# Attention projections issued in two halves, with a pair of score tiles between them

### Which function is being tuned?

```python
def xattn(q, k, v, ...):                    # q = layernorm(x), k = v = ctx
    wq = (q @ wq_w.T + wq_b).reshape(b, t, H, DH)      # H = DH = 16
    wk = (k @ wk_w.T + wk_b).reshape(b, t, H, DH)
    wv = (v @ wv_w.T + wv_b).reshape(b, t, H, DH)
    scores = jnp.einsum('bthd,bshd->bhts', wq, wk) / jnp.sqrt(jnp.float32(DH))
    attn = jnp.einsum('bhts,bshd->bthd', softmax(scores, axis=-1), wv).reshape(b, t, d)
    return attn @ wo_w.T + wo_b
def ffn(x, router_w, w1, w2):
    probs = softmax(x @ router_w.T); topv, topi = top_k(probs, 2)
    cw = one_hot(topi) * (topv / topv.sum())           # weights of two experts
    return sum_e cw[:, e] * (gelu(x @ w1[e]) @ w2[e])
x = x + xattn(layernorm(x), ctx, ctx, ...)             # x: (8, 512, 256) f32
x = x + ffn(layernorm(x), router_w, w1, w2)
```

### What does the change do?

Each projection (qk_piece, v_piece, o_piece) can now be issued in two parts. The first part, which carries the waits, goes after the third pair of score tiles of the step; the second, which signals the semaphore, goes after the fourth pair, where the whole stood. In the query and key projections a half is one of the two terms of the sum, and skip_group_check is set, as other matmuls now stand within an accumulation group. The small pieces at a step's end keep their place behind it. The prologue and the output projection of the last batch use both halves at once, as before.

```diff
@@ -1064,26 +1064,33 @@
                     i_ = tr(M[1][:, P * tt:P * tt + P], xn[:, tt, P * c:P * c + P], ident[:])
                 i_.then_inc(S["xnT_ps"], 1)
 
-            def qk_piece(n, i, after, m=2):
-                if after is not None:
-                    pe.wait_ge(*after)
-                if i >= 2:
-                    pe.wait_ge(S["ct_in"], 16 * (n + 1))
-                else:
-                    pe.wait_ge(S["xnT_sb"], 2 * n + 2)
+            def qk_piece(n, i, after, m=2, halves=(0, 1)):
+
+                if 0 in halves:
+                    if after is not None:
+                        pe.wait_ge(*after)
+                    if i >= 2:
+                        pe.wait_ge(S["ct_in"], 16 * (n + 1))
+                    else:
+                        pe.wait_ge(S["xnT_sb"], 2 * n + 2)
                 w, src = ((wq, xnT), (wk, ct))[i // 2]
                 h = i % 2
-                for c in range(KC):
-                    i_ = mm(M[m][:], w[:, c, P * h:P * h + P], src[:, c, :], start=(c == 0), stop=(c == KC - 1))
-                i_.then_inc(S["qk_ps"], 1)
-
-            def v_piece(n, h, after, m=2):
-                pe.wait_ge(*after)
-                for q in range(2):
+                for c in halves:
+                    i_ = mm(M[m][:], w[:, c, P * h:P * h + P], src[:, c, :], start=(c == 0), stop=(c == KC - 1),
+                            skip_group_check=True)
+                if 1 in halves:
+                    i_.then_inc(S["qk_ps"], 1)
+
+            def v_piece(n, h, after, m=2, halves=(0, 1)):
+
+                if 0 in halves:
+                    pe.wait_ge(*after)
+                for q in halves:
                     t_ = 2 * h + q
                     for c in range(KC):
                         i_ = mm(rows_of(m)[:, q], ct[:, c, P * t_:P * t_ + P], wv[:, c, :], start=(c == 0), stop=(c == KC - 1))
-                i_.then_inc(S["v_ps"], 1)
+                if 1 in halves:
+                    i_.then_inc(S["v_ps"], 1)
 
             def max_piece(G, par, after):
                 pe.wait_ge(*after)
@@ -1104,14 +1111,17 @@
                     i_ = tr(M[1][:, P * tt:P * tt + P], attn[:, tt, P * c:P * c + P], ident[:])
                 i_.then_inc(S["attnT_ps"], 1)
 
-            def o_piece(t, h, after, m=2):
-                pe.wait_ge(*after)
-                pe.wait_ge(S["attnT_sb"], 2 * t + 2)
-                for q in range(2):
+            def o_piece(t, h, after, m=2, halves=(0, 1)):
+
+                if 0 in halves:
+                    pe.wait_ge(*after)
+                    pe.wait_ge(S["attnT_sb"], 2 * t + 2)
+                for q in halves:
                     t_ = 2 * h + q
                     for c in range(KC):
                         i_ = mm(rows_of(m)[:, q], attnT[:, c, P * t_:P * t_ + P], wo[:, c, :], start=(c == 0), stop=(c == KC - 1))
-                i_.then_inc(S["o_ps"], 1)
+                if 1 in halves:
+                    i_.then_inc(S["o_ps"], 1)
 
             def xn2T_piece(t, c, after):
                 pe.wait_ge(*after)
@@ -1213,28 +1223,31 @@
                     if s == 14:
                         pvt_piece(4 * b + 2, (S["attn_g"], 4 * b + 2))
 
-                def end(s):
+                def half(s, z):
+
                     if s in QK_STEPS and not last:
                         k = QK_STEPS.index(s)
                         after = ((S["v_sb"], 2 * b + 2), (S["r_s"], 4 * n + 1),
                                  (S["r_s"], 4 * n + 2) if first else (S["x1_s"], 2 * t + 2), (S["r_s"], 4 * n + 3))[k]
-                        qk_piece(n, ORDER[k], after)
+                        qk_piece(n, ORDER[k], after, halves=(z,))
+                    if s == 4 and not first:
+                        o_piece(t, 0, (S["v_sb"], 2 * b + 2) if last else (S["r_s"], 4 * n + 2), halves=(z,))
+                    if s == 5 and not first:
+                        o_piece(t, 1, (S["x1_s"], 2 * t + 1), halves=(z,))
+                    if s == 14 and not last:
+                        v_piece(n, 0, (S["r_s"], 4 * n + 4) if first else (S["lgT_sb"], t + 1), halves=(z,))
+                    if s == 15 and not last:
+                        v_piece(n, 1, (S["v_sb"], 2 * n + 1), halves=(z,))
+
+                def end(s):
                     if s == 3 and not first:
                         attnT_piece(t, 1, (S["attnT_sb"], 2 * t + 1))
-                    if s == 4 and not first:
-                        o_piece(t, 0, (S["v_sb"], 2 * b + 2) if last else (S["r_s"], 4 * n + 2))
-                    if s == 5 and not first:
-                        o_piece(t, 1, (S["x1_s"], 2 * t + 1))
                     if s == 9 and not first:
                         xn2T_piece(t, 1, (S["xn2T_sb"], 2 * t + 1))
                     if s == 10 and not first:
                         lg_piece(t, (S["neg"], 2 * (4 * b + 3) + 2))
-                    if s == 14 and not last:
-                        v_piece(n, 0, (S["r_s"], 4 * n + 4) if first else (S["lgT_sb"], t + 1))
                     if s == 14 and not first:
                         rank_piece(t, None if last else (S["neg"], 2 * (4 * b + 4) + 2))
-                    if s == 15 and not last:
-                        v_piece(n, 1, (S["v_sb"], 2 * n + 1))
 
                 for s in range(STEPS):
                     for j in range(4):
@@ -1245,6 +1258,8 @@
                             middle(s)
                             if not (first and s == 0):
                                 values(b, s - 1, first)
+                        if j >= 2:
+                            half(s, j - 2)
                     end(s)
 
 
```

### What does the profiler show before the change?

The page is one execution under the profiler, slowest core; times in us unless marked ns, Lnnn a source line. Parts: engine busy times, 40 slices in busy tenths (PEclk is TensorE's granted clock), DMA queues, the critical chain, the costliest instruction groups (busy, mean ns, idle before and its releaser), DMA issues.

```text
span 1138.5 us, 24426 instructions
## 1 busy us (share of the span) xinstructions
PE 991.0 (87%) x8084; PEld 594.9 (52%) x8085; DVE 774.0 (68%) x1726; ACT 506.5 (44%) x965; POOL 460.7 (40%) x321
## 2 busy tenths in 40 slices
PE   4799997997989989979979775399999999999996
PEld 2133432432423423424423222399888998998995
DVE  3787789888888888888887863455544555554553
ACT  3276674664664665655755561122222222222221
POOL 5017344554474374384284443223223232232232
PEclk9599998998997998989979896599999999999998
DMA  5745553753762753645546215324354343434332
GB/s 155 173 124 128 170 155 67 239 156 76 220 159 81 220 133 116 192 121 159 167 102 196 75 43 200 96 42 109 58 120 112 50 106 57 119 48 118 47 46 37
DMA packets 118472, 136.42 MB, mean 120 GB/s; under 512 B 30960, under 2 KB 108912, under 8 KB 115344
## 3 DMA queue, kind: packets, MB, share of 16 engines
q1 hardware_dynamic: 100928, 99.62, 32.8%
q0 software_dynamic: 14064, 34.51, 13.1%
q10 hardware_dynamic: 3424, 1.60, 0.5%
HBM read 83.05 MB, written 52.37 MB: 119 GB/s over the span
## 4 chain that ended last, share of the span: by engine, by line
PE 65%; DVE 16%; DMA 9%; ACT 4%; issue 3%; POOL 1%; SPq 1%; POOLq 0%; ACTq 0%; DVEq 0%
PE PV L1319 13%; PE A L1306 12%; PE PV L1179 10%; PE A L1158 9%; PE Bp L1167 7%; DVE mx L738 5%; PE M L1077 4%; DMA meta_in<-rows_d 4%; PE M L1113 3%; DMA out_rows<-pvs,meta_id 3%; DVE rt L788 2%; PE M L1085 2%; DVE rt L782 2%; ACT pT L622 2%; DMA qst<-mneg 1%
## 5 line engine op out<-in xcount | busy, mean ns | idle before, releaser
L738 DVE TENSOR_REDUCE mx<-A 128x1 f32<-128x512 f32 x512 | 336.3, 685 | 101.9 <-PE A L1158 99.1
L622 ACT ACTIVATE pT<-Bp 128x512 f32<-128x512 f32 x512 | 284.4, 597 | 216.0 <-PE Bp L1167 214.7
L1158 PE MATMUL A<-kst,qst 96*128 96x512 bf16 x512 | 213.1, 417 | 59.3 <-DVE mx L738 48.8
L483 POOL DMA_INDIRECT out_rows<-pvs,meta_id x68 | 113.9, 1675 | 289.4 <-DVE pvs L1041 276.9
L1167 PE MATMUL Bp<-qst,kst 98*128 98x512 bf16 x512 | 205.9, 404 | 8.8 <-DMA qst<-mneg 4.3
L1319 PE MATMUL PV<-whl,xnT 128*128 128x256 f16 x1632 | 192.5, 276 | 11.9 <-DVE xnT L1034 11.9
L683 ACT ACTIVATE xt<-A 128x512 f32<-128x512 f32 x136 | 81.2, 597 | 268.1 <-DVE xnT L1034 256.9
L1306 PE MATMUL A<-xT,whl 128*128 128x128 f16 x3264 | 195.9, 221 | 2.6 <-DVE xT L1024 1.8
L1306 PEld LDWEIGHTS A<-xT,whl 128*128 128x128 f16 x3264 | 189.7, 99 | 5.5 <-issue 3.2
L1158 PEld LDWEIGHTS A<-kst,qst 96*128 96x128 bf16 x512 | 50.2, 98 | 269.0 <-DVE mx L738 209.9
L1319 PEld LDWEIGHTS PV<-whl,xnT 128*128 128x128 f16 x1632 | 158.0, 99 | 31.7 <-DVE xnT L1034 13.2
(11 more groups left out here) (151 smaller groups left out, 980.4 us busy)
## 6 DMA issues: line engine op xcount, KB each, us to landing
wst<-in_w SPq DMA_DIRECT2D x16, 1024.0 KB, 8.0
wsp<-wsh SPq DMA_DIRECT2D x16, 1024.0 KB, 5.1
whl<-wsp POOLq DMA_DIRECT2D x8, 2048.0 KB, 9.3
xrow<-rows_d SPq DMA_DIRECT2D x71, 128.0 KB
scr_k<-parts SPq DMA_DIRECT2D x48, 128.0 KB
kst<-scr_k SPq DMA_DIRECT2D x32, 192.0 KB, 5.4
scr_q<-parts SPq DMA_DIRECT2D x48, 128.0 KB
qst<-scr_q SPq DMA_DIRECT2D x32, 192.0 KB, 5.6
```

What stands on the lines that cost most here:

```text
L483: pool.indirect_dma_start(out, bass.IndirectOffsetOnAxis(meta_id[:, 0:1], axis=0), ys, None, compute_op=ALU.add).then_inc(S["scat"], 16)
L622: nc.scalar.activation(pT[:, s % 2, j, :], Bp[:, j % 2, :], ACT.Exp).then_inc(S["exp"], 1)
L738: v.tensor_reduce(mx[:, (h // 4) % 2, h % 4, j:j + 1], A[:, j % 2, :], AX.X, ALU.max).then_inc(S["red"], 1)
L1158: mm(A[:, j % 2, :], qst[0:KS, g, h % 4, P * j:P * j + P], kst[0:KS, g, h % 4, :], start=True, stop=True).then_inc(S["a_done"], 1)
```

### How long did it take before?

| | |
|---|---|
| time, median of 3 runs | 1139.34 us (1135.49 to 1142.7) |
| profiled execution, its own time | 1140.12 us |
| its span | 1138.5 us |
| PE (TensorE matmul) busy | 991.0 us, 87% |
| DVE (VectorE) busy | 774.0 us, 68% |
| ACT (ScalarE) busy | 506.5 us, 44% |
| POOL (GpSimd) busy | 460.7 us, 40% |
| mean granted TensorE clock | 0.924 of full speed |

### What did the forecast say?

TensorE and VectorE were taken to bound the attention batches in turn; 7 x (0.6 + 0.3 + 0.1) + 6 x 0.7 = 11 us, taken as 9 after absorption, gave 1148 us, range 1138 to 1161.

### What happened to the run time?

About level: a run takes 0.42% more time than it did.

The changed kernel takes 1144.92 us (median of 20 runs, 1139.42 to 1148.42) against 1139.18 us for the kernel before, measured beside it (20 runs, 1134.95 to 1143.16). The ratio is 1.0042, interval 1.0028 to 1.0057: slower by 0.42%, or 4.8 us. (The two medians by themselves are 5.7 us apart, the two means 4.9; the interval runs from 3.2 to 6.5 us.) The profiled execution spans 1145.5 us.

What follows compares the result with a forecast made beforehand.

Steps and rivals of the forecast that it cites:

- Step 7: Reductions run on into the second normalisation and five more reductions without a pause: about 0.7 us later, in six batches.
- Step 3: Fourth tile ready 0.6 us later, on top of TensorE's 1.02 us wait for the normalisation, in seven batches.
- Step 1: A similar delay of the fourth tile, cushioned by only 0.36 us of idle time: about 0.3 left, in seven batches.
- Step 15: At the step's end 0.48 us of idle time cushions the delay: about 0.1 us left, in seven batches.
- gaps it did not follow: Unspecified gaps should absorb some of the summed 11 us, so 9 was taken.
- The other side: Smoother tile supply during projections shrinks the roughly 1 us waits at the normalisations: 7 x 1 us, so 1132 us.
- The feared fall of the clock: Longer waits could bring TensorE's clock down in steps where it is the bound: a larger loss, no size given.

### Why was the prediction right, and where its sum was off?

**Main cause.** The change makes the kernel 4.8 us slower (0.42%) because the fourth score tile of a step is now computed half a projection (0.86 us) later, while VectorE's long work of that step (a normalisation, or the placement of tokens) stands, in its fixed order, behind the reduction of just this tile. Before, the projection ran on TensorE while VectorE did that work. TensorE then waits: 0.59 us more per batch for the second normalisation behind step 7, 0.4 us behind the placement of tokens in step 15, 0.2 to 0.7 us for the first normalisation in step 3. That is 8.0 us over the attention stage, read by laying the two traces over each other at the value products of every step. The routing steps give 3.1 back and other steps 0.7, so that 4.2 are left. With the cuts only in steps 1, 3, 7 and 15 the whole loss was there (ratio 1.0044, interval 1.0026 to 1.0062); with the cuts only in steps 4, 5, 6 and 14 it was gone (1.0015, 0.9995 to 1.0035); with the cut in step 7 alone the trace had its 0.59 us and no other.

**The direction.** The prediction argued that TensorE has the same work, that no wait could be filled by a half, and that VectorE's end-of-step work slips. All of this held. Two halves take 1.72 us from start to start, as the whole did. With no cut at all but the whole projection ahead of the fourth tile the kernel took 1178.02 us against 1136.37: the place counts, not the cut. ScalarE's fourth exponential comes later in all eight steps with a cut, but only three of them lose, and these are the ones where VectorE normalises or places tokens at the end. (With the cuts in steps 4, 5, 6 and 14 alone a fourth shows: behind the statistics at the end of step 6 0.2 us per batch are lost in step 7, which the cut of step 7 hides when it is there.)

**The time.** 1148 us was forecast in a range of 1138 to 1161; it is 1144.92. Of the forecast terms:

- Step 7, 0.7 us in six batches, 4.2 in all: measured 0.59, 3.5 in all.
- Step 3, 0.6 us in seven batches, 4.2 in all: measured 0.7 in two and 0.2 in five, 2.2 in all. The delay was right, but it was taken to pass through whole. Before, VectorE's small operations ahead of the normalisation were themselves held up, one of them for 1.00 us, until the GpSimd operation beside it ended; that overlap is shorter when they start later. They took 1.9 us from first to last before (377.57 to 379.47) and 1.4 after (380.12 to 381.48), and this hid most of the slip. In the first two batches none of them was held up before (0.15 to 0.17 us each), and there the slip passed through whole, as forecast. The two operations before:

```profile
378.47 1.00 DVE L716 TENSOR_TENSOR nt<-nt 128x4 f32<-128x4 f32 x1
378.28 1.17 POOL L378 TENSOR_TENSOR parts<-rest,parts 128x512 bf16<-128x512 f32 x1
```

- Step 1, 0.3 us in seven batches, 2.1 in all: measured nothing. The reduction of the third tile of step 2 starts 0.43 us after that tile's matmul before (372.19 to 372.62) and 0.44 after (374.03 to 374.47): VectorE came to it no later than the tile was ready, so the slip had ended there.
- Step 15, 0.1 us, 0.7 in all: measured 0.4 in six batches, 2.4 in all. The 0.48 us of idle time behind the placement was counted as a cushion of VectorE's. But that idle time lies behind the first two reductions of the next step, and TensorE's third tile needs the first reduction behind the placement: before, it found it done; now the tile comes 1.39 us behind the start of the value products and not 1.00.

The gross loss of the three places is thus 8.0 us, before rounding, where 11 were summed. That steps 1 and 15 together come to 2.4 us where 2.8 were forecast is luck: one was forecast too high by 2.1, the other too low by 1.7. The step 15 term failed in its mechanism, the step 3 and step 1 terms in their size.

**What was given back.** The prediction took 2 us off for gaps it did not follow. The traces give back 3.1 us in the routing steps 11 to 15, by another road than unused gaps. There VectorE, not TensorE, sets the pace, and two things change with the moment at which the steps start.

First, which of its tiny operations meet a running GpSimd operation. In one batch the same routing, on VectorE, before (first fence) and after (second):

```profile
252.43 1.06 DVE L778 TENSOR_TENSOR rt<-lg,sm 128x32 f32<-128x32 f32 x1
...
254.02 1.61 DVE L780 TENSOR_SCALAR rt<-rt 128x32 f32<-128x32 f32 x1
...
256.14 3.23 DVE L782 TENSOR_TENSOR rt<-rt,iota_e 128x32 f32<-128x32 f32 x1
...
261.28 3.97 DVE L788 SCALAR_TENSOR_TENSOR rt<-rt,lg 128x32 f32<-128x32 f32 x1
```

```profile
255.77 0.42 DVE L780 TENSOR_SCALAR rt<-rt 128x32 f32<-128x32 f32 x1
...
256.70 1.64 DVE L782 TENSOR_TENSOR rt<-rt,iota_e 128x32 f32<-128x32 f32 x1
...
259.55 2.52 DVE L786 TENSOR_TENSOR rt<-iota_e,sm 128x32 f32<-128x32 f32 x1
...
264.41 3.54 DVE L796 TENSOR_TENSOR rt<-rt,iota_e 128x32 f32<-128x32 f32 x1
```

The held-up operations sum to 9.87 us before and 8.12 after, 1.75 less, and this batch gives back 1.78 us. Operations of this shape take 0.18 us when nothing holds them. This is one batch only: in the five others the held-up time of the routing operations is the same before and after to 0.04 us. It is no accident of one execution, though: the kernels with cuts in steps 1, 3, 7 and 15 and with the cut in step 7 alone show the same 1.75 and 1.76 us less in the same batch and give back 1.9 and 1.65 us there, and the kernel with cuts in 4, 5, 6 and 14 shows neither (9.1 us held up beyond 0.19 us each, as before; 7.35 in the three others).

Second, the granted clock of TensorE. The windows view of one batch's routing, 12 us in each kernel, before and then after:

```profile
341.00:353.00 12.00, 9.62 (x31) 2.73 (x35) 11.63 (x25) 4.18 (x7) 5.98 (x2) 0.50 0.14 21
```

```profile
343.00:355.00 12.00, 8.87 (x31) 2.36 (x35) 11.59 (x26) 4.18 (x7) 6.00 (x2) 0.72 0.14 22
```

The seventh number is the mean granted clock: 0.50 of full speed, so the lower of its two levels throughout, against 0.72. It had fallen after waits of 0.97, 0.53 and 3.14 us for VectorE in the kernel before, and about the same waits stand in the kernel after. This batch gave back 0.6 us. Over the routing steps of six batches TensorE had the lower clock for 75 us before and 55 after. That the clock did it was not tried apart from the rest, and batch by batch the two do not go closely together: with 6.8 us less at the lower clock one batch gave back 0.6 us and another 0.3. The six batches gave back 0.5, 1.8, 0.6, 0.8, -0.6 and 0.3 us; the kernel with cuts in steps 1, 3, 7 and 15, another program in another execution, gave back 0.7, 1.9, 0.6, 0.8, -0.6 and 0.3. The two agree to 0.2 us in every batch, so chance between executions is small here, and what is given back most likely belongs to the change: about 1.8 us of it by the held-up operations. By what road the other 1.3 us come stays open.

**The other side.** The strongest way to a faster kernel was a smoother supply of tiles, with the waits at the normalisation shrinking. They grew: in the batch at 380 us from 1.02 to 1.19 us, and over the stage from 5.2 to 7.8 us. The feared fall of the clock in the steps bound by TensorE did not come: from 360 to 460 us the mean granted clock is 0.93 before and 0.95 after.

### What carries over to other kernels?

Before spreading a block of one engine's work more evenly, list what the other in-order engine has queued behind the item that the block is moved ahead of: a bulky block at the end of a step can be the cover for the neighbour's bulky work, and cutting it moves that work out from under it. If cutting is wanted at all, it is free only in the steps with nothing long behind the delayed item: with cuts in steps 4, 5, 6 and 14 alone, steps 4, 5 and 14 lost nothing, and step 6, which has statistics behind it, 0.2 us per batch. Overlaying two traces by one mark per step shows what busy times and totals hide: here a net of 4.2 us was 8.0 us lost in three places, 3.1 gained in another and 0.7 gained in small amounts.

### What did the runs show of the hardware?

A VectorE operation of 128x32 elements, 0.18 us alone, took up to 3.97 us beside a GpSimd operation, and mostly ended with it. In the kernel before, the one that starts at 261.28 and takes 3.97 us ends at 265.25, and GpSimd's operation beside it at 265.21:

```profile
255.69 5.36 POOL L395 TENSOR_SCALAR wst<-wst 128x2048 f32<-128x2048 f32 x1
261.14 4.07 POOL L397 TENSOR_TENSOR wsh<-wst,wsh 128x2048 f16<-128x2048 f32 x1
```

The Trainium skill, "SBUF — State Buffer", section "Who interferes with whom", says that a VectorE instruction with two SBUF inputs and a GpSimd instruction that reads SBUF share an exclusive port, and that the loser blocks for the whole instruction. The trace agrees for the second of these rows. It does not quite for the first: the VectorE operation held up beside it ended at 259.37, 3.7 us after that GpSimd operation's start and 1.7 us before its recorded end, and the one in the kernel after again 3.7 us after the start (258.39 to 262.07). The reductions of the score tiles, which read PSUM, took 0.68 us beside the same GpSimd operations as elsewhere.

In the last batch the GpSimd operation of the first of those two rows (2048 elements, 5.4 us) met two VectorE operations one after the other, and held up both:

```profile
662.42 5.37 POOL L395 TENSOR_SCALAR wst<-wst 128x2048 f32<-128x2048 f32 x1 [10.58 <-ACT wsh L579]
```

```profile
663.37 2.73 DVE L778 TENSOR_TENSOR rt<-lg,sm 128x32 f32<-128x32 f32 x1
666.13 1.69 DVE L780 TENSOR_SCALAR rt<-rt 128x32 f32<-128x32 f32 x1
```

So it does not let go for good at 3.7 us: the first VectorE operation ended at 666.10, again 3.7 us after the start, and the next, begun at 666.13, only at 667.82, with the recorded end (667.79).

Putting VectorE's bulky work ahead of the fourth reduction, in order to take the delay off its path, cost 13 us: with two buffers, a tile that waits unreduced for 2.8 us stops TensorE in the next step, for 1.2 us there.
